# Token-major attention output, and short operations around the expert gate in another order

## The diff under test

Before, the products of the attention output hold VP (the scaled values) still and move up to 512 columns of E (the exponentials), which gives the output with features on the partitions; ScalarE copies it to SBUF and TensorE transposes it back. After, a 128x128 piece of E is held still and the 128 columns of VP move, so the output stands in PSUM with tokens on the partitions; the copy and the transposes are gone. In columns moved the two are alike: 36 pairs of 128x128 pieces per batch. One `down` group comes from step 10 to a place ahead of the attention output, and the product that makes the softmax sum (`sum_all`) stands ahead of the first half of the attention output instead of behind it. Around the gate, the first layer norm of the next batch is taken in two parts per half on ScalarE, its variance comes earlier on VectorE, VectorE's share of `y2T` comes one or two steps earlier, GpSimd's `ffn_pow` one step earlier, and `ffn_out` stands ahead of step 20's product instead of behind it.

```diff
@@ gpsimd body
-                    if k == (8 if last else 20) and not first:
+                    if k == (8 if last else 19) and not first:
                         ffn_pow(f - 1, 1)
@@ tensor
-            def attend(b, h, j0, j1):
+            def attend(b, h):
 
                 pe.wait_ge(vp_ready, NH * b + h + 1)
                 if h == 1:
                     pe.wait_ge(ez_ready, b + 1)
-                end = TPH * (h + 1)
-                for j in range(j0, j1):
-                    u = UNITS.index((h, j))
-                    c0 = UNIT_COL[u]
-                    last = nc.tensor.matmul(SC[1 - h][:, c0:HALF], VP[:, u, :],
-                                            E[:, UNIT_AT[u]:UNIT_AT[u] + HALF - c0], start=j == 0, stop=j == end - 1)
-                if j1 == end:
-                    last.then_inc(pv_ps, 1)
-
-            def oT(b, h):
-                pe.wait_ge(o_ev, NH * b + h + 1)
-                transposes(SC[1 - h], lambda t: OT[:, (h * TPH + t) * P:(h * TPH + t + 1) * P]).then_inc(oT_ps, 1)
+                for t in range(TPH):
+                    js = range(TPH * h + t + 1)
+                    for j in js:
+                        u = UNITS.index((h, j))
+                        at = UNIT_AT[u] + t * P - UNIT_COL[u]
+                        last = nc.tensor.matmul(SC[1 - h][:, t * P:(t + 1) * P], E[:, at:at + P], VP[:, u, :],
+                                                start=j == 0, stop=j == js[-1])
+                last.then_inc(pv_ps, 1)
@@ tensor body
-                        if k >= LAG_D and (last or k != SCORES_AT + 3):
+                        if k >= LAG_D and (last or k not in (SCORES_AT + 3, SCORES_AT + 4)):
                             down(f, k - LAG_D, first)
...
                         up_projection(f, k + 3)
+                        down(f, k + 4 - LAG_D, first)
+                        sum_all(b)
                     if k == 7:
-                        attend(b, 0, 0, TPH)
-                        sum_all(b)
+                        attend(b, 0)
                     if k == 8:
-                        attend(b, 1, 0, 2)
-                        oT(b, 0)
-                        attend(b, 1, 2, NT)
-                    if k == 9:
-                        oT(b, 1)
+                        attend(b, 1)
@@ scalar
             def o_squares(b, h):
-                act.wait_ge(oT_ps, NH * b + h + 1)
+                act.wait_ge(pv_ps, NH * b + h + 1)
...
-            def evacuate(b, h):
-                act.wait_ge(pv_ps, NH * b + h + 1)
-                nc.scalar.activation(OT[:, h * HALF:(h + 1) * HALF], SC[1 - h][:, :], ACT.Copy).then_inc(o_ev, 1)
@@ scalar body
                     if k == 8:
-                        evacuate(b, 0)
                         o_squares(b, 0)
-                        evacuate(b, 1)
...
-                    if k == 19:
-                        ln1(b + 1, 0)
+                    if k == 17:
+                        ln1_front(b + 1, 0)
+                    if k == 18:
+                        ln1_back(b + 1, 0)
                     if k == 20:
-                        ln1(b + 1, 1)
+                        ln1_front(b + 1, 1)
+                    if k == 21:
+                        ln1_back(b + 1, 1)
@@ vector body
                     if routed(k) and (last or k != SCORES_AT + 1):
                         weigh(f, k)
+                    if k == 20 and not first and not last:
+                        ffn_out(f - 1, 1)
                     if not (first and k < 2):
                         product(f, k)
...
-                    if k == (8 if last else 20) and not first:
+                    if k == 8 and last:
                         ffn_out(f - 1, 1)
...
-                    if k == 14 and b < NB - 1:
+                    if k == 12 and b < NB - 1:
                         ln1_variance(b + 1, 0)
-                    if k == 16 and b < NB - 1:
+                    if k == 13 and b < NB - 1:
                         ln1_variance(b + 1, 1)
+                    if k == 15:
+                        y2T(b, 0)
                     if k == 17:
-                        y2T(b, 0)
-                    if k == 18:
                         y2T(b, 1)
```

More of the change, by code:

```diff
@@ L238, in sandwich @@
         pv_ps = sem("pv_ps")
-        o_ev = sem("o_ev")
-        oT_ps = sem("oT_ps")
         pow2 = sem("pow2")
@@ L787, in _ @@
             fill(5)
-            attend(0, 0, 0, TPH)
+            attend(0, 0)
             sum_all(0)
[L790 to L793, removed]
+            attend(0, 1)
             fill(14)
@@ L849, in f_squares, with normalise @@
                 last.then_inc(f_squared, 1)
-            def normalise(b, h, scale, offset):
-                for t in range(h * TPH, (h + 1) * TPH):
+            def normalise(b, h, scale, offset, part=slice(0, TPH)):
+                for t in range(h * TPH, (h + 1) * TPH)[part]:
                     last = nc.scalar.activation(Y[:, t, :], X[:, b, t, :], ACT.Identity, scale=scale[:, t:t + 1],
@@ L857, in ln1, with ln1_front, ln1_back @@
             def ln1(b, h):
-                if b > 0:
-                    act.wait_ge(y2T_ps, NH * b)
                 act.wait_ge(pow1, NH * b + h + 1)
                 normalise(b, h, rs_x, off_x).then_inc(y_ready, 1)
+            def ln1_front(b, h):
+                act.wait_ge(y2T_ps, NH * b)
+                act.wait_ge(pow1, NH * b + h + 1)
+                normalise(b, h, rs_x, off_x, slice(0, TPH // 2))
+            def ln1_back(b, h):
+                normalise(b, h, rs_x, off_x, slice(TPH // 2, TPH)).then_inc(y_ready, 1)
             def ln2(b, h):
@@ L1018, in _ @@
             nc.scalar.activation(Wu_h[:, :], Wu_s[:, :], ACT.Copy).then_inc(wu_upper, 1)
-            evacuate(0, 0)
             o_squares(0, 0)
@@ L1023, in _ @@
             nc.scalar.activation(Wd_h[0:LASTC, NC - 1, :], Wd_s[0:LASTC, NC - 1, :], ACT.Copy).then_inc(wd_upper, 1)
-            evacuate(0, 1)
             x_squares(0, 0)
@@ L1033, in _ @@
             silu(0, 0, True)
+            act.wait_ge(y2T_ps, NH)
             ln1(1, 0)
```

## What the kernel has to compute

```python
scores = jnp.where(causal, q @ k.T / scale, -1e30)      # per batch, 1024 x 1024
m = max over both axes; e = exp(scores - m)
w = e / sum over both axes
attn = w @ v                                            # (1024, 128)
x = x + layernorm(attn)
topw, topi = top_k(softmax(xf @ gate_w.T), 2); topw /= topw.sum()
y = sum_e wdense[:, e] * ((silu(xf @ wg[e]) * (xf @ wu[e])) @ wd[e])
shared = (silu(xf @ swg) * (xf @ swu)) @ swd
x = x + layernorm(y + shared)
```

## The kernel as it stood

| what | value |
|---|---|
| median of 3 runs | 416.97 us (416.64 to 417.49) |
| profiled execution's own time | 417.06 us |
| its span | 415.3 us |
| PE busy | 371.1 us (89%) |
| DVE, ACT, POOL busy | 265.7, 267.1, 215.3 us (64%, 64%, 52%) |
| chain that ended last, by engine | PE 66%, DVE 16%, ACT 9%, issue 6%, POOL 2% |
| granted TensorE clock, mean | 0.979 of full speed |

### Profiler output for the unedited kernel

How to read it: one execution, slowest core, us unless ns; L and a number is a source line. 1 busy time by engine, 2 the same in 40 slices (tenths; PEclk the granted TensorE clock), 3 DMA queues, 4 the chain that set the end, 5 groups by cost and what they waited for, 6 DMA issues and landing times.

```text
span 415.3 us, 5554 instructions
## 1 busy us (share of the span) xinstructions
PE 371.1 (89%) x1658; PEld 280.1 (67%) x1658; DVE 265.7 (64%) x592; ACT 267.1 (64%) x669; POOL 215.3 (52%) x239
## 2 busy tenths in 40 slices
PE   3889768998999989998997799998899899999992
PEld 2565545775577868765675688775587787887881
DVE  5567644955459894955559585856456685674761
ACT  4553767656597966655796866656598756655552
POOL 3906733610478675411577665420386475576762
PEclk9999998899999999999999989999999899999998
DMA  7710002930130004630220002830120004662000
GB/s 217 220 52 2 1 0 65 217 101 27 52 101 2 0 26 143 162 106 9 68 78 2 25 27 67 212 104 26 51 103 0 25 27 130 184 206 68 11 15 25
DMA packets 27181, 30.72 MB, mean 74 GB/s; under 512 B 3048, under 2 KB 15824, under 8 KB 27152
## 3 DMA queue, kind: packets, MB, share of 16 engines
q1 hardware_dynamic: 26576, 30.24, 25.4%
q10 hardware_dynamic: 576, 0.13, 0.2%
HBM read 28.14 MB, written 2.23 MB: 73 GB/s over the span
## 4 chain that ended last, share of the span: by engine, by line
PE 66%; DVE 16%; ACT 9%; issue 6%; POOL 2%; POOLq 0%; DVEq 0%; ACTq 0%
PE SC L595 7%; PE GB L285 5%; PE GB L287 5%; PE GB L286 5%; PE UB L285 5%; PE UB L286 5%; PE UB L287 5%; PE DB L673 5%; PE DB L670 5%; PE DB L671 5%; PE SC L520 3%; ACT Y L853 3%; PE SC L563 2%; ACT E L892 2%; DVE work L1256 2%
## 5 line engine op out<-in xcount | busy, mean ns | idle before, releaser
L450 POOL TENSOR_TENSOR H_l<-work,H_h 128x512 fp32r<-128x512 f32 (+1 forms) x112 | 144.4, 1292 | 148.2 <-ACT H_h L922 116.4
L922 ACT ACTIVATE H_h<-work 128x512 fp32r<-128x512 f32 (+1 forms) x112 | 70.1, 626 | 15.4 <-DVE work L1269 14.2
L1256 DVE TENSOR_TENSOR work<-UB,WS 128x512 f32<-128x512 f32 x88 | 60.4, 686 | 22.8 <-PE UB L287 21.8
L928 ACT ACTIVATE GB<-GB 128x512 f32<-128x512 f32 x88 | 51.4, 587 | 34.1 <-PE GB L287 33.5
L1269 DVE TENSOR_TENSOR work<-work,GB 128x512 f32<-128x512 f32 x88 | 60.4, 687 | 12.4 <-ACT GB L928 6.5
L285 PE MATMUL GB<-Y_h,Wg_h 128*128 128x512 f32 (+1 forms) x112 | 48.1, 429 | 0.4 <-DVE Y_l L1187 0.4
L285 PE MATMUL UB<-Y_h,Wu_h 128*128 128x512 f32 (+1 forms) x112 | 45.8, 409 | 2.6 <-DVE work L1271 1.8
L670 PE MATMUL DB<-H_h,Wd_h 128*128 128x512 f32 (+1 forms) x112 | 45.8, 409 | 0.2
L673 PE MATMUL DB<-H_l,Wd_h 128*128 128x512 f32 (+1 forms) x112 | 44.9, 401 | 0.4 <-POOL H_l L450 0.4
L671 PE MATMUL DB<-H_h,Wd_l 128*128 128x512 f32 (+1 forms) x112 | 45.0, 401 | 0.0
L287 PE MATMUL GB<-Y_h,Wg_l 128*128 128x512 f32 (+1 forms) x112 | 44.9, 401 | 0.0
(11 more groups left out here) (207 smaller groups left out, 707.2 us busy)
## 6 DMA issues: line engine op xcount, KB each, us to landing
WS<-wT_rows SPq DMA_DIRECT2D x32, 256.0 KB, 4.1
WS<-wT_rows SPq DMA_DIRECT2D x16, 224.0 KB, 4.5
WS<-wT_rows SPq DMA_DIRECT2D x16, 192.0 KB, 3.7
WS<-wT_rows SPq DMA_DIRECT2D x16, 160.0 KB, 4.1
WS<-wT_rows SPq DMA_DIRECT2D x16, 128.0 KB, 4.3
out<-X SPq DMA_DIRECT2D x8, 256.0 KB, 2.3
X<-in_L_attn_x SPq DMA_DIRECT2D x3, 512.0 KB, 3.7
WS<-wT_rows SPq DMA_DIRECT2D x16, 96.0 KB, 3.4
```

The lines of the kernel that those rows point to most:

```text
L450: nc.gpsimd.tensor_tensor(H_l[0:r, q, :], H[0:r, q, :], H_h[0:r, q, :].bitcast(F32), ALU.subtract).then_inc(lo_ready, 1)
L922: nc.scalar.activation(H_h[0:r, k % RING, :], H[0:r, k % RING, :], ACT.Copy).then_inc(hi_ready, 1)
L928: nc.scalar.activation(GB[s % 3][:, :], GB[s % 3][:, :], ACT.Silu).then_inc(s_ready, 1)
L1256: v.tensor_tensor(TU[:, s % 2, :], UB[s % 2][:, :], WS[:, w, :], ALU.mult).then_inc(u_used, 1)
```

## Expected

TensorE was taken to bound the kernel where the change acts. Gains of 7.6 us (attention output) and up to 6.1 us (gate) sum to 13.7 us; less one microsecond for VectorE, this gave 404.3 us, within 400.5 to 409.0 us.

## Timing with the edit

New time over old: 0.9617, so faster.

The kernel after took 400.46 us (median of 4 runs, 399.30 to 401.92) against 416.81 us before: 16.4 us less; the ratio of the means is 0.9617, with a 95% interval of 0.9567 to 0.9668. The profiled execution took 399.30 us, its span is 397.5 us.

What follows compares the result with a forecast made beforehand.

Steps and rivals of the forecast that it cites:

- The attention output: Attention output, batches 1 to 3: removed transposes and TensorE waits for the copy, ez and VP save 2.5 us each, 7.6 us.
- The products at the same rate per column: Attention output's products: they should cost what they did; rates cited were 1.6 ns a column (new shape) and 1.9 ns (old).
- The waits around the gate: TensorE's waits for Y_l (2.2 us, once) and ffn_out (3.9 us, twice) should nearly go: up to 6.1 us.
- Three edits a step earlier each: Around the gate: y2T, ffn_pow and ffn_out each coming a step earlier should together nearly remove the waits, up to 6.1 us.
- One microsecond off for VectorE: Right after the attention: one microsecond taken off the gain, as VectorE has both variances in steps 12 and 13.
- Nothing for batch 0: Attention output in batch 0: no gain counted, because other engines' preparation of the weights holds the chain there.

## Looking back

### Why the prediction was right, and what it left out

The forecast was 404.3 us, within 400.5 to 409.0 us; 400.46 us was measured. The direction was right. The point was 3.8 us too slow, and the median stands 0.04 us under the range's low end, with two of the four runs below it, so the range held by no more than a rounding. That the miss was not larger is partly luck, as one term was too hopeful and three were too cautious.

The main cause of the outcome is the order around the gate, and in it one line. With GpSimd's power of the feed-forward norm moved one step earlier alone, the kernel took 409.17 us against 416.36 us; with all edits around the gate and the old attention output, 405.9 us against 416.25 us; with the new attention output and the old gate, 412.8 us against 416.25 us. The whole change took 16.4 us off. Traces are compared from the transpose of the softmax maximum in batch 1 to the last transposes of the feed-forward output, where the whole change is worth 15.8 us and the sum of the prediction 12.7 us.

- **The attention output: 2.5 us a batch, 7.6 us.** Right as a size: from the maximum to the next layer norm's transposes, each of three batches took 2.65 us less, 1.51 us by the token-major form (measured alone) and 1.14 us by the order of the sum and the down group. Behind it, 0.6 us a batch was lost again, above all in a new wait of TensorE for VectorE's product. With the gate already reordered, the attention part is worth 2.1 us a batch by the traces (from the run with the gate alone to the kernel after, 300.85 us became 294.59 us); with the old gate it was worth 3.7 us in three batches, since much of the rest was lost around the gate.
- **The products at the same rate per column.** Right: 72 short records took 8.04 us, 1.74 ns a column against a forecast of 1.6 to 1.9. (The 1.9 took the duration of a group of old products, 2.42 us, whose end is modelled; from its start to the next product's it is 2.26 us, 1.8 ns a column.) The Trainium skill, "TensorE: Matmul & The Clock Gate", section "Part 2: What happens when you issue a matmul", says that TensorE can pull the load of the next weights ahead of the running product; the trace agrees, with a record every 0.112 us although each load was busy 0.192 us.
- **The waits around the gate: up to 6.1 us.** Right that they go, and all did: from the second layer norm's transposes to the gate, three batches took 6.6 us less. But the price was read from the wait rows alone, and that is the step that failed: a wait of TensorE was charged at its length, and what stands behind the gate was put at nothing. It gave 3.1 us more, most of the 3.8 us that the forecast was off: 1.26 us in batch 1, 0.38 us in batch 2 and 1.47 us in batch 3. Behind both late gates of before, in batches 2 and 3, TensorE ran for about 3.3 us at a granted clock of 0.50, 1.2 GHz, while busy throughout. In batch 3 this accounts for the whole gain: products of no use ahead of the gate kept the clock up there without starting the gate sooner, and the stretch behind it took 1.56 us less. In batch 2 the full clock gave 1.29 us up to the next transposes, and most of it was lost again in a wait of 0.7 us for YT_l, one of VectorE's results.
- **Three edits a step earlier each.** The prediction shared the gate's wait among y2T, ffn_pow and ffn_out. The power alone removes it: GpSimd had stood idle for 2.28 us ahead of it, waiting for ScalarE behind a layer norm of 1.66 us. The other edits around the gate add about 3.4 us in the traces (304.28 us became 300.85 us): the wait of 2.2 us for Y_l, and 1.3 us behind the gate of batch 1.
- **One microsecond off for VectorE.** Under-sized as a loss: 1.9 us were lost between the two sets of the second layer norm's transposes, with new waits for VectorE's product of 1.4 us in all, beside the wait of 0.7 us for YT_l in batch 2. In batch 1, where the gate did not wait, two waits for VectorE of 0.8 us in all behind the gate went with the reorder, and the stretch behind the gate became 1.3 us shorter.
- **Nothing for batch 0.** Nearly right: from its maximum to that of batch 1, 67.54 us became 68.11 us, 0.6 us longer.

### What to carry to other kernels

A short operation that releases a long chain (here four numbers per partition on GpSimd) should not stand in its engine's stream behind a long one that waits for a third engine; look at the idle row ahead of it, and at what that row names. Where TensorE waits, read the granted clock of the few microseconds behind the wait as well: in batch 3 the stretch at half speed cost 1.56 us behind a wait of 1.2 us. Whether the full clock pays depends on the next wait: in batch 2 TensorE then waited for VectorE, and 0.4 us was left. And a gain ahead of a stall can be lost at the stall: the attention part was worth 2.1 us a batch with the gate mended and 1.2 us a batch without.

### What the runs showed of the hardware

The clock does not fall by the length of the idle time alone. A wait of 2.2 us for Y_l in batch 2 was followed by full speed in before (1.00 from 226 to 230 us) and with the power alone moved, and by 0.50 with the attention part alone and by products at half speed with the token-major form alone. Products of no use in the gate's wait kept the clock at 1.00 in batch 3, in the traces of both kernels that had them, and did not in batch 2, in either. The Trainium skill, "TensorE: Matmul & The Clock Gate", section "What's actually happening", says that the throttled state is the default and that activity releases it; the full clock behind every gate of batches 1 to 3 that did not wait agrees, the two filled waits of batch 2 do not follow from it. Each of these readings is of one execution, and the mean granted clock of the kernel before lay between 0.968 and 0.983 in 21 executions; so chance from one execution to the next is not excluded as part of where the clock falls.

Small operations of VectorE took up to eight times their time while GpSimd worked. Timeline of before, batch 2, all engines:

```profile
219.58 2.55 POOL L450 TENSOR_TENSOR H_l<-work,H_h 128x512 fp32r<-128x512 f32 x2
220.26 0.63 DVE L1110 TENSOR_TENSOR dif_x<-st_x 128x4 f32<-128x4 f32 x1
220.81 0.15 DVE L1111 TENSOR_TENSOR sum_x<-st_x 128x4 f32<-128x4 f32 x1
220.89 1.26 DVE L1112 TENSOR_TENSOR vs_x<-st_x 128x4 f32<-128x4 f32 x1
```

The two long ones end where GpSimd's two products end (about 220.9 and 222.1 us); the one between them fits into the change from one to the other. In the kernel after, the same two operations (dif_x and vs_x) took 0.17 and 0.16 us in batch 2, at 207.29 and 207.45 us, with GpSimd idle. The Trainium skill, "SBUF — State Buffer", section "Who interferes with whom", says that a VectorE instruction with two inputs in SBUF contends with a GpSimd instruction that reads SBUF, and that the order of issue decides which of the two blocks; these rows agree, as GpSimd's products had begun first. What it was worth here was not measured by itself.
